# The last sample's layers among the next stage's transforms, channel statistics by running sums on ScalarE, and one weighing a sample moved off GpSimd

**Profiler page.** The page is one execution under the profiler, slowest core; times in us unless marked ns, Lnnn a source line. Parts: engine busy times, 40 slices in busy tenths (PEclk is TensorE's granted clock), DMA queues, the critical chain, the costliest instruction groups (busy, mean ns, idle before and its releaser), DMA issues. The chain is left out here.

```text
span 5958.0 us, 56171 instructions
## 1 busy us (share of the span) xinstructions
PE 5216.5 (88%) x11680; PEld 2146.1 (36%) x11680; DVE 5365.7 (90%) x4895; ACT 3178.3 (53%) x3625; POOL 5405.1 (91%) x2340
## 2 busy tenths in 40 slices
PE   6889998888998989889888888999888899987588
PEld 2333333333333333333333333333333333333232
DVE  4899999999999999999999999999999999999584
ACT  3555555555555555555555555555555555555341
POOL 4999999999999999999999999999999999999500
PEclk8999999999999999999999999999999999999797
DMA  4554444445444444544545445454544544455126
GB/s 111 121 127 101 119 115 120 108 109 133 105 116 109 120 121 103 126 120 100 122 120 120 106 111 132 102 118 110 120 116 104 130 114 106 113 124 122 40 62 170
DMA packets 288927, 677.30 MB, mean 114 GB/s; under 512 B 126453, under 2 KB 126869, under 8 KB 286325
## 3 DMA queue, kind: packets, MB, share of 16 engines
q1 hardware_dynamic: 285108, 665.29, 45.7%
q10 hardware_dynamic: 3520, 9.44, 0.5%
HBM read 575.86 MB, written 48.23 MB: 105 GB/s over the span
## 5 line engine op out<-in xcount | busy, mean ns | idle before, releaser
L733 POOL TENSOR_TENSOR state<-du,bt 128x1024 f32<-128x1024 f32 x1536 | 3591.2, 2359 | 55.5 <-PE ypsum L476 54.4
L476 PE MATMUL ypsum<-state,ident 128*128 128x512 f32 x6144 | 2984.6, 625 | 287.4 <-POOL state L741 179.3
L690 ACT ACTIVATE decay<-delta,aneg 128x1024 f32<-128x1024 f32 x1536 | 1704.6, 1113 | 1366.2 <-DVE state L964 1018.7
L958 DVE TENSOR_TENSOR_SCAN decay<-decay,state 128x1024 f32<-128x1024 f32 x832 | 1901.1, 2285 | 72.1 <-ACT decay L690 54.0
L476 PEld LDWEIGHTS ypsum<-state,ident 128*128 128x128 f32 x6144 | 1199.1, 200 | 1827.4 <-issue 1461.1
L741 POOL TENSOR_TENSOR state<-state,ct 128x1024 f32<-128x1024 f32 x704 | 1659.7, 2358 | 48.7 <-DVE state L958 48.5
L958 DVE TENSOR_TENSOR_SCAN state<-decay,state 128x1024 f32<-128x1024 f32 x704 | 1604.3, 2279 | 19.2 <-ACT decay L690 18.9
L964 DVE TENSOR_TENSOR state<-decay,ct 128x1024 f32<-128x1024 f32 x832 | 1015.2, 1220 | 65.5 <-DMA ct<-bc_d 4.8
L364 PE MATMUL mp<-xpad,r 96*96 96x512 f32 x1152 | 534.0, 596 | 2.5 <-DVE x L923 0.9
L364 PE MATMUL ma<-yn,selj 128*96 128x512 f32 x768 | 341.8, 595 | 3.2 <-ACT yn L631 2.1
L471 PE MATMUL ypsum<-yn,ident 128*128 128x512 f32 x384 | 236.6, 748 | 105.2 <-ACT yn L631 103.8
(11 more groups left out here) (174 smaller groups left out, 3614.0 us busy)
## 6 DMA issues: line engine op xcount, KB each, us to landing
bt<-bc_d SPq DMA_DIRECT2D x2048, 128.0 KB, 2.9
ct<-bc_d SPq DMA_DIRECT2D x2048, 128.0 KB, 4.4
du<-r SPq DMA_DIRECT2D x192, 128.0 KB, 2.4
bc_d<-r SPq DMA_DIRECT2D x64, 256.0 KB, 3.0
xin<-in_x SPq DMA_DIRECT2D x33, 384.0 KB, 3.9
du<-xrev SPq DMA_DIRECT2D x96, 128.0 KB, 2.4
du<-xwrap SPq DMA_DIRECT2D x96, 128.0 KB, 2.4
x3d<-x SPq DMA_DIRECT2D x32, 384.0 KB, 3.9
```

The lines of the kernel that those rows point to most:

```text
L476: last = nc.tensor.matmul(ypsum[:, HALF * h:HALF * (h + 1)], ident[:, :], state[u % STATE_RING][:, HALF * h:HALF * (h + 1)], start=(m == 0 ...
L690: nc.scalar.activation(decay[u % DECAY_RING][:, :], delta[:, j, :], ACT.Exp, scale=aneg[:, j, n:n + 1]).then_inc(exp_done, 1)
L733: nc.gpsimd.tensor_tensor(state[u % STATE_RING][:, :], du[:, j, :], bt[m][:, :], ALU.mult).then_inc(dbu_done, 1)
L958: V.tensor_tensor_scan(h if pool_weighs(u) else d, d, h, 0.0, ALU.mult, ALU.add).then_inc(scan_done, 1)
```

**Starting point.**

| what | value |
| --- | --- |
| time, median of 3 runs | 5951.45 us (5950.42 to 5951.89) |
| the profiled execution's own time | 5959.83 us |
| its span | 5958.0 us |
| TensorE matmul busy | 5216.5 us (88%) |
| VectorE busy | 5365.7 us (90%) |
| ScalarE busy | 3178.3 us (53%) |
| GpSimd busy | 5405.1 us (91%) |
| mean granted TensorE clock | 0.934 |

**Computes.**

```
x = x + conv_with_routed_experts(group_norm(x))        # layer 0, 3x3 taps
h = group_norm(x)                                      # layer 1: selective scan, 4 directions, 16 states
x_dbl = einsum('bkdl,kcd->bkcl', xs, x_proj_weight)
dts, Bs, Cs = split(x_dbl, [6, 6 + 16], axis=2)
delta = softplus(einsum('bkrl,kdr->bkdl', dts, dt_projs_weight) + dt_projs_bias)
state = exp(delta * A) * state + (delta * u) * B_t;  y = sum_n(state * C_t)
x = x + gelu(batch_norm(conv1x1([g, max_of_neighbours - g])))   # layer 2, g = group_norm(x)
x1 = conv1x1(group_norm(x), conv1_w)                   # layer 3: 24 channels
  # fractional and plain Fourier transforms of x1, magnitude and angle mixed over channels, inverse transforms
x = x + conv1x1(concat([x_0o, ifrft, x_1o]), conv2_w)
```

**Change tried.**

- `pool_weighs`: GpSimd weighs the odd units but 15, 31 and 47 (before: but 11 and 35).
- Statistics: in place of `bn_stats` and `bn_aggr` on VectorE, the additions that make a layer's input sum it up as they go (`accum_out`), TensorE makes group means from the sums, ScalarE takes the squared distances from the mean with a sum, and TensorE makes the variance.
- The low-rank product that makes delta takes one matmul a half and block instead of two; its second direction's rows are copied beside the first's by two small DMAs a sample. The steps around it (magnitude, sum) work on 1024 columns at once instead of 512, and so do the Gelu and its addition.
- The last sample's `post` stands in `layer_3`'s program, step by step between the transforms of the first half; images of the second half are loaded once it has stored its own. The buffers that it needs are kept over both parts, and the ring of samples for the end (`ROOM`) has 7 instead of 9. The order of `layer_3`'s steps differs in places.

```
 def pool_weighs(u):
-    return u % 2 == 1 and u % 24 != 11
+    return u % 2 == 1 and u not in (15, 31, 47)
...
+            def squares(steps, psteps, b, n, bank, dst, src):
+                v = sm[:, n - 1, :]
+                wait_step(act, psteps, b, f"ga{n}")
+                nc.scalar.activation(v[:, NEGMEAN:NEGMEAN + 1], bank[0:C, 0:1], ACT.Copy, scale=-1.0).then_inc(steps.sem, 1)
+                wait_step(act, steps, b, f"mg{n}")
+                nc.scalar.activation(dst, src, ACT.Square, bias=v[:, NEGMEAN:NEGMEAN + 1],
+                                     accum_out=v[:, SQUARES:SQUARES + 1]).then_inc(steps.sem, 1)
...
-            def stats(steps, b, n, img):
-                v = sm[:, n - 1, :]
-                for h in range(2):
-                    V.bn_stats(v[:, 6 * h:6 * h + 6], img[:, HALF * h:HALF * (h + 1)]).then_inc(steps.sem, 1)
-                dve.drain()
-                V.bn_aggr(v[:, 12:14], v[:, 0:12]).then_inc(steps.sem, 1)
+            def add_and_sum(out, bank, add, n, h):
+                return V.scalar_tensor_tensor(out, bank, 1.0, add, ALU.mult, ALU.add,
+                                              accum_out=sm[:, n - 1, SUM0 + h:SUM0 + h + 1])
...
             def low_rank(bank, steps, vsteps, b, j, h):
-                job(bank, steps, b, f"dt{j}{h}", [(t[:, :], dtw[:, j, f, :], xb[:, f, HALF * h:HALF * (h + 1)])
-                                                  for f in range(2)], [(vsteps, f"dl{j}{h}")])
+                job(bank, steps, b, f"dt{j}{h}", [(t[:, :], dtw[:, j, :], xb[:, 0, HALF * h:HALF * (h + 1)])],
+                    [(vsteps, f"dl{j}")])
...
+                if s == AT["sync"]["dt"]:
+                    passed_step(prea, b, "xt1")
+                    for n in range(2):
+                        at = 64 * n + 2 * STATES
+                        sp.dma_start(xb[at + RANK + 1:at + 2 * RANK + 1, 0, :], xb[at:at + RANK, 1, :]
+                                     ).then_inc(dt_in, 16)
...
+            setup(V.memset(r2[:, :], 0.0))
...
-            def tail(b, p):
-                for s in range(SLOTS):
-                    post(b, p, s)
...
+            end.post["dve"]("cb0")
+            end.post["dve"]("cb1")
+            end.post["dve"]("nm3")
+            turn_rows(0, 0)
+            end.post["dve"]("m0")
+            end.post["dve"]("m1")
+            end.post["dve"]("x3")
+            turn_rows(0, 1)
+            end.post["dve"]("nm4")
+            turn_rows(0, 2)
             angle(0, 0)
             turn_rows(0, 3)
             angle(0, 1)
+            apply_masks(0)
             turn_rows(1, 0)
             angle(0, 2)
```

More of the change, by code:

```diff
@@ L50, in wait_step, with gn_v, gn_a @@
     wait(eng, steps.sem, steps.value(b, name))
[L53 to L65, removed]
+def gn_v(n):
+    return [f"{s}{n}" for s in ("n1", "n2", "n3", "nb")]
+def gn_a(n):
+    return [f"{s}{n}" for s in ("mg", "sq", "ln", "ex")]
+SOFT = ("ab", "ee", "el")
+PRE_V = gn_v(1) + ["pa", "po", "r1", "rr", "cv0", "cv1"] + gn_v(2) + ["s1", "b1", "dl0", "dl1"]
+PRE_A = (["su1"] + gn_a(1) + ["xp", "er", "wl", "w0", "w1"] + gn_a(2) + ["xs0", "xs1", "xs2", "xf0", "xf1", "xs3",
+         "xt0", "xt1", "xd"] + [f"{s}{j}" for j in range(2) for s in SOFT])
 PRE_G = ["du0", "du1"]
@@ L106, in sb, with kept @@
             return ctx.enter_context(nc.sbuf_tensor(name, shape, dt))
+        def kept(name, shape, dt=F32):
+            return keep.enter_context(nc.sbuf_tensor(name, shape, dt))
         def sem(name):
-            return ctx.enter_context(nc.semaphore(name))
+            return keep.enter_context(nc.semaphore(name))
+        last = Last()
+        selj = kept("selj", [128, 2, NBLK, C])
+        gmean = kept("gmean", [C, C])
+        l2w = kept("l2w", [C, 2, C])
+        c1w = kept("c1w", [C, C3])
+        cols = kept("cols", [128, 16])
+        sm = kept("sm", [C, 4, 16])
+        xwrap = kept("xwrap", [C, HH + 4, WW + 4])
+        yn = kept("yn", [128, NBLK, L])
+        xr_room, x2_room, xmax_room = [kept(f"xr{p}", [128, L]) for p in range(2)], kept("x2", [128, L]), kept("xmax", [128, L])
+        xr, x2, xmax = [t[0:C, :] for t in xr_room], x2_room[0:C, :], xmax_room[0:C, :]
+        ypsum = keep.enter_context(nc.psum_tensor("ypsum", [128, L], F32))
+        mm = keep.enter_context(nc.psum_tensor("mm", [128, L], F32))
+        mp, ma = mm[:, 0:HALF], mm[:, HALF:L]
+        last.room = [xr_room[0], yn[:, 0, :], yn[:, 1, :], yn[:, 2, :], xr_room[1], x2_room, xmax_room]
+        last.ypsum, last.mm, last.post = ypsum, mm, {}
         ident = sb("ident", [128, 128])
-        selj = sb("selj", [128, 2, NBLK, C])
-        gmean = sb("gmean", [C, C])
         selg = sb("selg", [128, NGROUP, C])
@@ L330, in body, with last_post @@
                         pre(i + 1, 1 - p, s)
-            def tail(b, p):
-                for s in range(SLOTS):
-                    post(b, p, s)
-                passed(x_in, 16 * NB + 16)
-                passed(x3_out, 16 * NB)
-                passed(x1_out, 16 * NB)
+            def last_post(name):
+                for s in range(AT["sync"][name], AT["sync"][name] + STEP_SLOTS.get(name, 1)):
+                    post(NB - 1, (NB - 1) % 2, s)
+            last.post["sync"] = last_post
             sp.dma_start(xin[:, :], x_of(0)).then_inc(x_in, 16)
@@ L424, in pre @@
                             wait_step(pe, prea, b, "xt1")
+                            wait(pe, dt_in, b * 32 + 32)
                             low_rank("pa"[h], prep, prev, b, j, h)
@@ L496, in fillers, with last_post @@
                     pre(i + 1, 1 - p, s)
[L498 to L502, removed]
+            def last_post(name):
+                for s in range(AT["pe"][name], AT["pe"][name] + STEP_SLOTS.get(name, 1)):
+                    post(NB - 1, (NB - 1) % 2, s)
+            last.post["pe"] = last_post
             for s in range(SLOTS):
                 pre(0, 0, s)
-            samples_loop(pe, body, tail)
+            samples_loop(pe, body)
+            for u in range(UNITS - SUM_LAG, UNITS):
+                sum_states(NB - 1, (NB - 1) % 2, u)
         @block.scalar
@@ L554, in pre @@
                 at = AT["act"]
+                if s == at["su1"]:
+                    wait(act, x_in, b * 16 + 16)
+                    wait_step(act, prep, b - 1, "cv1")
+                    nc.scalar.activation(xpad[:, 1:1 + HH, 1:1 + WW], hw(xin[:, :]), ACT.Copy,
+                                         accum_out=sm[:, 0, SUM0:SUM0 + 1]).then_inc(prea.sem, 1)
+                if s == at["sq1"]:
+                    squares(prea, prep, b, 1, ma, xpad[:, 1:1 + HH, 1:1 + WW], hw(xin[:, :]))
                 if s == at["rt1"]:
-                    root(prea, prev, b, 1)
+                    root(prea, prep, b, 1, ma)
                 if s == at["xp"]:
                     wait_step(act, prev, b, "nb1")
-                    wait_step(act, prep, b - 1, "cv1")
                     normalise(1, xpad[:, 1:1 + HH, 1:1 + WW], hw(xin[:, :])).then_inc(prea.sem, 1)
@@ L613, in late @@
             def late(b, p, s):
-                for h in range(2):
-                    if s == AT["act"][f"z2{h}"]:
-                        magnitude(latea, latep, b, 2, h)
+                if s == AT["act"]["z2"]:
+                    magnitude(latea, latep, b, 2)
                 for part in range(2):
@@ L635, in post @@
                 at = AT["act"]
-                if s == 4:
+                if s == 2 * SUM_LAG:
                     evacuate(b, 5)
+                if s == at["sq3"]:
+                    if not (isinstance(b, int) and b == NB - 1):
+                        wait_u(act, b + 2)
+                    squares(poa, pop, b, 3, ma, xwrap[:, :, :].rearrange("p h w -> p (h w)")[:, 0:L], x2[:, :])
                 if s == at["rt3"]:
-                    root(poa, pov, b, 3)
+                    root(poa, pop, b, 3, ma)
                 if s == at["xw"]:
                     wait_step(act, pov, b, "nb3")
-                    if not (isinstance(b, int) and b == NB - 1):
-                        wait_u(act, b + 2)
                     x = hw(x2[:, :])
@@ L658, in post @@
                 if s == at["ge"]:
-                    for h in range(2):
-                        t = (ma, mp)[h]
-                        wait_step(act, pop, b, f"l{h}")
-                        nc.scalar.activation(t[0:C, :], t[0:C, :], ACT.Gelu, scale=bn_scale,
-                                             bias=bn_bias).then_inc(poa.sem, 1)
+                    wait_step(act, pop, b, "l1")
+                    nc.scalar.activation(mm[0:C, :], mm[0:C, :], ACT.Gelu, scale=bn_scale,
+                                         bias=bn_bias).then_inc(poa.sem, 1)
                     nc.scalar.preload_act_table_set(EXP_LN_SET)
+                if s == at["sq4"]:
+                    squares(poa, pop, b, 4, ma, xmax[:, :], x2[:, :])
                 if s == at["rt4"]:
-                    root(poa, pov, b, 4)
+                    root(poa, pop, b, 4, ma)
```

(202 more changed lines are left out.)

308 lines of the change are left out of this document (134 added, 174 removed).

**Estimate beforehand.** The prediction took GpSimd to bound the sample loop: 5951.5 us, minus 75 for one weighing fewer a sample, minus 32 at the end, plus 3 in the prologue, gave 5848 us, between 5822 and 5880.

**Effect.** The kernel now needs 0.54% less time.

| | before | after |
| --- | --- | --- |
| time, median of 5 runs each on the same chip | 5951.89 us | 5920.17 us |
| ratio, 95% interval | | 0.9946 (0.9931 to 0.9960) |
| profiled execution: time, span | 5959.83, 5958.0 us | 5918.99, 5917.2 us |
| one sample, mean of samples 1 to 30 | 172.18 us | 172.13 us |
| first state product of the last sample to the end of the span | 542.1 us | 503.6 us |

The kernel got 32 us faster by the medians, not 103. The two profiled executions lie 40.8 us apart (the one of before was 8 us above its median), and these 40.8 us divide as follows. The samples' starts (GpSimd's first state product of a sample, read from the timeline) say that the loop up to the last sample gained 2.4 us (5415.91 against 5413.56); the last sample and all behind it gained 38.5 us. The gain forecast for the loop did not come; that for the end did.

What follows compares the result with a forecast made beforehand.

Steps and rivals of the forecast that it cites:

- The gain forecast for the loop: Loop over samples: one weighing fewer a sample on GpSimd was to save 32 x 2.36 = 75 us.
- that for the end: Last sample's layers, which ran alone before: about 32 us of 82 us were to go.
- The step that failed: Sample loop: GpSimd's 73 operations of 2.36 us, about 172.3 us a sample, set the pace; one fewer saves 75 us.
- VectorE was to fall to near 153 us a sample: Sample loop: VectorE, about 161 us, gains a 1.22 us weighing, loses eight bn_stats of 0.68 us and small operations.
- ScalarE and TensorE were not to bind: Sample loop: ScalarE, 56% busy, gets some 5 us more a sample; TensorE loses half the delta products; neither limits.
- The way to the other side: Squares and sums in ScalarE's queue delay decays, GpSimd waits 3.5 us more a sample: about 5965 us; chance of slower 0.03.
- About 32 us of the 82 us at the end were to go: Kernel's end: VectorE starts layer 3's angles after the fourth normalisation, about 48 us after the last weighing, instead of 82.
- what follows the first angle, forecast to stay: Kernel's end: the part after VectorE starts the angles of layer 3 was to be as long as before.
- The first sample's prologue: Start of the kernel: copying the low-rank rows and the memset were to add perhaps 3 us.

**Why the prediction was wrong.**

The kernel took 5920.17 us; forecast were 5848 us, 5822 to 5880.

- The step that failed: GpSimd sets the pace of the loop over samples, so one weighing (the product of a state with C) less a sample is 32 x 2.36 = 75 us less. A sample took 172.18 us before and 172.13 after. With the weighing moved alone, all else as before, the kernel took 5956.42 us, ratio 1.0007 (0.9998 to 1.0017). The error is in how the busy rows were read: 73 operations of 2.36 us gave 172.3 us, just the sample's time. But the operations of GpSimd overlap a little, and 1017 of them kept it busy for 2351.07 us, 2.31 us each. So its own work was 168.8 us a sample, and 3.4 us were waits. These waits, small as they are, were the sign that something else set 172 us; with less work they grew (for scans from 20.9 to 52.3 us in 2400 us with the weighing moved alone). The overlap as the timeline of the kernel after has it, the second row starting 2.30 us behind a row of 2.35 us:

```profile
3309.17 2.35 POOL L793 TENSOR_TENSOR state<-state,ct 128x1024 f32<-128x1024 f32 x1 [2.00 <-DVE state L965]
3311.47 4.66 POOL L783 TENSOR_TENSOR state<-du,bt 128x1024 f32<-128x1024 f32 x2
```

- The main cause of the measured outcome: the loop's pace is a chain of waits and work that goes round once a sample over GpSimd (46 of 172 us in one sample of the kernel after), VectorE (64), TensorE (58) and ScalarE (5); other samples share it out otherwise. The change took work from three engines (5.4 us a sample from VectorE, 4.3 from TensorE, 2.3 from GpSimd), and a round took as long as before. What shows it: a sample's scan has 48 units, and three weighings of VectorE cut short at units 10, 12 and 14, on the chain, gave 5825.37 us; the same cut at units 8, 24 and 40, beside it, gave 5916.02 us against 5920.17.
- In the new kernel the moved weighing was not only without gain but a loss. With the old choice of units put back it took 5882.46 us, 38 us less, and a sample 170.59 us: the rest of the change gained 1.6 us a sample, and the new choice gave this back. That the two came out equal is chance. In the new choice unit 35 is GpSimd's, within its stretch of the chain, and unit 47, behind it, is not. With unit 35 left out in place of 47, 21 weighings in both, it took 5871.84 us. So with the same count the place decides; with units 11, 27 and 43 left out it took 5916.61 us.
- VectorE was to fall to near 153 us a sample, and ScalarE and TensorE were not to bind. VectorE fell to 155.4 us (2166.86 of 2400 us, 13.94 samples). That ScalarE at 56 to 59% busy would not matter was wrong in kind: VectorE's scans waited 83 us in 2400 for its decays, against 26 before, and one place of this is behind the routing's exponential, for which ScalarE stood 5.44 us waiting for TensorE. Two of its steps put 2 of a sample's 96 slots later brought 20 us. The waits, first before, then after:

```profile
DVE decay L958 <- ACT decay L690: 23.2, 42, 1.0
DVE state L958 <- ACT decay L690: 2.5, 6, 0.4
```

```profile
DVE decay L965 <- ACT decay L738: 49.1, 37, 3.3
DVE state L965 <- ACT decay L738: 33.9, 36, 1.6
```

- The way to the other side, that such waits for decays would make the sample 3.5 us longer, came in its first half alone: they grew by 4.1 us a sample, and the sample stayed at 172.13 us. With the old choice of units they were longer still, 114.5 us in 2400, and the kernel was faster, so their sum does not tell the pace.
- About 32 us of the 82 us at the end were to go, as the last sample's layers run among the next stage's transforms (82 less the 48 us that were to stay is 34). This held in its mechanism and nearly in size: VectorE's first angle of layer 3 starts 55.0 us behind GpSimd's last weighing, 26.7 us less, and the whole from the start of the last sample to the end got 38.5 us shorter in the profiled executions. It is nearly all that the kernel gained. 4.3 us of the 38.5 came with the moved weighing alone in the old kernel; what follows the first angle, forecast to stay, got 4.0 us shorter.
- The first sample's prologue was to get 3 us longer. It did not: GpSimd's first product starts at 86.8 us in both.

The Trainium skill, Perfetto Trace Analysis, section Identifying the Most-Contended Engine, advises to take the engine of the highest occupancy as the one to optimise first. This case's runs differ: GpSimd had 98.0% in the loop before, and taking 1.4% of its work away left the time where it was. The same page, section Optimization Strategy, says to look for the gaps on that engine and what releases them. Here this agrees with the runs: the gaps of 3.4 us a sample were the sign, and following them back over the engines gave the chain.

**What to carry to other kernels.**

An engine at 98% is not yet the one that sets the pace. Divide its busy time (not the sum of its instructions' durations, which may overlap) by the number of repetitions and hold it against the period; if anything is left over, walk back from its waits until the walk closes on itself, and count only work that lies on that circle. In this pipeline, with a fixed order on each engine, the circle crosses four engines, and the same operation was free in one slot and cost its whole duration on every repetition in another; test this by cutting the same work at two places. The circle can take turns between samples and move once something on it gets shorter, so walk it again after each change.

**What the runs showed that was not expected.**

- More work on the busiest engine made the kernel faster: 22 weighings instead of 21 on GpSimd, 5882.46 against 5920.17 us.
- GpSimd's multiplications of 128 x 1024 have durations of 2.35 to 2.36 us but start every 2.31 us when they run one behind the other (2351.07 us of busy time for 1017 of them before).
- Between the loop's last sum and the first product of the last sample's own layers TensorE stood still for 6.00 us, released by the load of the transforms' matrices by the profile (the row at 5593.72), though this product does not read them; that this load should stand behind was not tried.
